# Fused latent cross attention and spline feed-forward, in float32: output weight loads issued earlier, more transposes into a second bank, and the third output product moved behind the query down projection

**Trace summary.** One profiled execution on the slowest core, in us unless ns is written; L12 is line 12 of the kernel. 1 busy time (PEld: TensorE's weight loads), 2 busy tenths in 40 slices (PEclk: granted clock), 3 DMA queues, 4 the chain that ended last, 5 costly groups with the idle time before them and its releaser, 6 DMA issues.

```text
span 3336.0 us, 41227 instructions
## 1 busy us (share of the span) xinstructions
PE 3014.7 (90%) x13886; PEld 2422.6 (73%) x13886; DVE 2173.8 (65%) x4546; ACT 1649.8 (49%) x3220; POOL 948.6 (28%) x685
## 2 busy tenths in 40 slices
PE   8899888999989999899999999899998999989985
PEld 6777766777767778777777777677776777867772
DVE  4555656777567766676666765677656777566676
ACT  3655625555355544555454553555525555354553
POOL 5345561112321133111411114111141112421126
PEclk9999989999999999999999999999999999999995
DMA  7555565445644555444654445654465545644422
GB/s 247 177 202 202 199 228 192 165 167 180 235 141 157 174 219 205 160 158 165 226 191 154 169 164 209 203 173 153 149 239 172 174 168 192 223 146 163 144 90 29
DMA packets 178303, 592.73 MB, mean 178 GB/s; under 512 B 38304, under 2 KB 52256, under 8 KB 141744
## 3 DMA queue, kind: packets, MB, share of 16 engines
q1 hardware_dynamic: 173024, 589.21, 50.9%
q0 software_dynamic: 5072, 0.88, 0.6%
HBM read 471.31 MB, written 85.14 MB: 167 GB/s over the span
## 4 chain that ended last, share of the span: by engine, by line
PE 57%; DVE 9%; DMA 5%; SPq 5%; issue 4%; ACT 4%; POOL 2%; ACTq 0%; DVEq 0%; POOLq 0%
PE psA L2480 7%; PE psC L2572 6%; PE psD L2555 5%; PE psE L2572 4%; PE psB L2489 4%; DMA w_o_product<-w_o_split 4%; SPq L714 4%; PE psT L2542 3%; PE psD L2500 3%; PE psA L2432 3%; PE psS L2516 2%; PE psS L2517 2%; PE psS L2529 2%; PE psS L2525 2%; PE psS L2526 2%
## 5 line engine op out<-in xcount | busy, mean ns | idle before, releaser
L1445 ACT ACTIVATE exps_ring<-exps_ring,neg_max 128x512 f32<-128x512 f32 x512 | 370.1, 723 | 422.2 <-DVE neg_max L1867 421.4
L1459 ACT ACTIVATE probsT_hi<-psT 128x512 fp32r<-128x512 f32 x472 | 281.4, 596 | 500.9 <-PE psT L2542 498.9
L2572 PE MATMUL psC<-w_o_product,attn_product 128*128 128x512 f32 x1260 | 376.3, 438 | 154.7 <-DMA w_o_product<-w_o_split 127.4
L1867 DVE CUSTOM_DVE_ANT_0 exps_ring<-psS,mask 128x512 f32<-128x512 f32 x512 | 352.5, 689 | 203.4 <-PE psS L2529 189.0
L1879 DVE TENSOR_TENSOR probsT_lo<-psT,probsT_hi 128x512 fp32r<-128x512 f32 x472 | 325.1, 689 | 211.9 <-ACT probsT_hi L1459 211.0
L2572 PEld LDWEIGHTS psC<-w_o_product,attn_product 128*128 128x128 f32 x1260 | 245.4, 207 | 210.5 <-DMA w_o_product<-w_o_split 132.4
L1451 ACT ACTIVATE exps_ring<-exps_ring,row_sum_inverse 128x512 f32<-128x512 f32 x512 | 368.1, 719 | 49.3 <-DVE row_sum_inverse L1873 48.3
L2542 PE MATMUL psT<-ident,exps_ring 128*128 128x128 f32 x1888 | 286.7, 274 | 35.3 <-DVE probsT_lo L1879 34.5
L2542 PEld LDWEIGHTS psT<-ident,exps_ring 128*128 128x128 f32 x1888 | 224.8, 140 | 124.7 <-issue 47.1
L2480 PE MATMUL psA<-q_c_hi,w_uq_ring 128*128 128x512 f32 x768 | 279.6, 420 | 6.2 <-DVE rope_term L1832 6.0
L2572 PE MATMUL psE<-w_o_product,attn_product 128*128 128x512 f32 x1008 | 272.3, 405 | 0.0
(11 more groups left out here) (486 smaller groups left out, 6629.9 us busy)
## 6 DMA issues: line engine op xcount, KB each, us to landing
w_o_product<-w_o_split SPq DMA_DIRECT2D x190, 1024.0 KB, 5.7
w_uq_ring<-w_uq_split SPq DMA_DIRECT2D x112, 384.0 KB, 3.1
w_o_split<-w_o_product SPq DMA_DIRECT2D x28, 1024.0 KB, 5.4
w_uk_ring<-w_uk_split SPq DMA_DIRECT2D x112, 256.0 KB, 2.7
w_uv_quad<-w_uv_split SPq DMA_DIRECT2D x28, 1024.0 KB, 7.0
w_qr_sorted<-w_qr_split SPq DMA_DIRECT2D x28, 768.0 KB, 4.2
x_stage<-in_x_dram SPq DMA_DIRECT2D x32, 512.0 KB, 5.7
x_stage<-in_ctx_dram SPq DMA_DIRECT2D x32, 512.0 KB, 4.6
```

The lines of the kernel that those rows point to most:

```text
L1445: act.activation(E[:, qt, :], E[:, qt, :], ACT.Exp, scale=-1.0, bias=mx[:, i % 2, qt:qt + 1], accum_out=rs[:, i % 2, qt:qt + 1]).then_inc( ...
L1459: act.activation(PT[0][:, :, qt * P:(qt + 1) * P], turn_bank(q, i, qt)[:, :].rearrange("p (c n) -> p c n", c=TT), ACT.Copy)\
L1867: dve.tensor_tensor_reduce(E[:, qt, :], psS[qt % 2][:, :], mask[:, qt, :], -SCALE, BIG, ALU.add, ALU.min, mx[:, i % 2, qt:qt + 1]).then_in ...
L2572: mm_ = pe.matmul(ps[:, :], operand_part(n, a)[:, i, u, :], WO[:, n % 2, o, i, :], start=i + a + o == 0 and not goes_on, stop=i + a == 2, ...
```

**Starting point.**

| | before |
|---|---|
| median of 3 runs | 3339.93 us (3334.79 to 3342.32) |
| the profiled execution, its own time | 3337.86 us |
| its span in the trace | 3336.0 us |
| mean granted clock of TensorE | 0.95 |
| busy TensorE | 3014.7 us, 90% |
| busy VectorE | 2173.8 us, 65% |
| busy ScalarE | 1649.8 us, 49% |
| busy GpSimd | 948.6 us, 28% |
| all DMA queues, mean | 178 GB/s |

**Reference program.**

```python
xn = layernorm(x)
kv_c, q_c = ctx @ W_kvc, xn @ W_dq
q_nope, q_rope = q_c @ W_uq, rope(q_c @ W_qr)
k_nope, v, k_rope = kv_c @ W_uk, kv_c @ W_uv, rope(kv_c @ W_kr)
scores = (q_nope @ k_nope.T + q_rope @ k_rope.T) / sqrt(192)
scores = where(token_id - 8 <= key <= token_id, scores, -1e30)
x = x + (softmax(scores) @ v) @ W_o
x = x + spline_ffn(layernorm(x))     # picks one of 64 tiles per token by signs, and adds a piecewise linear term
```

**Patch.**

- In batches 1 to 7 the load of the first output weights of a quad (`load_o(b, q - 1, 0)`) is issued ahead of the copies of the rotated queries (`stack_head`) instead of behind the first three of them and behind two other loads.
- `turn_in_e`: the first quad puts tiles (head 2, tile 3) and (head 3, tile 1) into bank psE too, and every later quad (head 0, tile 1). Two waits go with it: that transpose waits for the product in psE to be drained, and `values(kt=1)`, which uses psE, for VectorE's reading of the transposed tile. In the first quad head 2 is now in the late order, as head 1 was.
- At the end of a batch `down_q(b + 1)` stands ahead of the products j = 2 instead of behind them, `attend` ahead of the stage's second transposes, and VectorE's and ScalarE's programs are put in the matching order.
- `rope_lo` reads bank psA twice before it needs psB. The last quad's product 0 is added before its product 2.
- In batch 0, and at its end, raw output weights use other rooms (`room_w`, `room_x` by quad), and some loads and splits stand in another order (not shown below).

```diff
@@ -464,7 +469,9 @@
         KVW, DQW = DB * KVC // 2, DB * QC // 3
 
         def turn_in_e(q, i, qt):
-            return q == 0 and qt % 2 == 1 and (i < 2 or (i == 2 and qt == 1))
+            if q == 0:
+                return qt % 2 == 1 and i + qt < HQ + TT - 2
+            return i == 0 and qt == 1
 
         def turn_bank(q, i, qt):
             return psE if turn_in_e(q, i, qt) else psT
...
@@ -741,6 +750,8 @@
                     return
                 if not plain_quad(b, q):
                     load_qr(b, q, nxt)
+                if q > 0:
+                    load_o(b, q - 1, 0)
                 stack_head(b, q, 0)
                 ffn_loads(b, q)
                 if between is not None:
...
@@ -749,8 +760,6 @@
                 for i in range(1, HQ - 1):
                     stack_head(b, q, i)
                 load_uk(b, q, 2, (q, 0))
-                if q > 0:
-                    load_o(b, q - 1, 0)
                 stack_head(b, q, HQ - 1)
                 if q > 0:
                     load_o(b, q - 1, 1)
...
@@ -941,14 +949,17 @@
                     if not first:
                         weights(1)
                     load_xs(b + 1, 3)
+                    load_dq(b + 1)
                     if first:
                         weights(1)
                     weights(2)
-                    load_dq(b + 1)
                     load_xs(b + 1, 4)
-                    weights(3)
+                    if not first:
+                        weights(3)
                     load_xs(b + 1, 5)
                     load_kvc(b + 1)
+                    if first:
+                        weights(3)
                     weights(4)
                     load_xs(b + 1, 6)
                     load_xs(b + 1, 7)
...
@@ -1590,23 +1605,27 @@
                         uq_hi(*ahead, n_ahead, uq_raw, (q, i))
 
                     normalise(b, q, i, 1)
-                    late = q0 and i == 1
+                    late = q0 and 1 <= i <= 2
                     if late:
                         q_hi(b, q, i + 1)
                         k_hi(b, q, i + 1)
                     expo(b, q, i, 2)
-                    if q > 0 and i == 1:
-                        product_hi(b, q - 1, 3)
-                    if not head0 and not late:
+                    if i == 0 and not head0:
                         attended(b, *before)
                     if not late:
                         turned(b, q, i, 0)
+                    if q > 0 and i == 1:
+                        product_hi(b, q - 1, 3)
+                    if i > 0 and not late:
+                        attended(b, *before)
                     if q > 0 and i == 2:
                         product_hi(b, q - 1, 5)
                     if i == HQ - 1 and not plain_quad(b, q):
                         product_hi(b, q, 0)
                     if first and q > 0 and i < 2:
                         wo_hi(q - 1, (1, 3)[i])
+                    if first and i == HQ - 1:
+                        wo_hi(q, 0)
                     if head0:
                         values(b, 0, 0)
                     if first and ahead[0] < NQ:
...
@@ -1821,19 +1839,19 @@
                     dve.wait_ge(s_rlo, b * NQ + q)
                 dve.wait_ge(fullA, pos_a(b, q, 0) + 1)
                 c.do(dve.tensor_tensor(rt[:, :], psA[:, :], cosT[:, :], ALU.mult), wait=False)
-                dve.wait_ge(fullB, pos_b(b, q, 0) + 1)
                 if not (n == 0):
                     for i in range(HQ):
                         dve.wait_ge(s_stack[i], 64 * (b * NQ + q))
                 else:
                     dve.wait_ge(s_wuv, 16)
+                dve.tensor_tensor(rr[:, 1, :], psA[:, :], sinT[:, :], ALU.mult).then_inc(freeA, 1)
+                dve.wait_ge(fullB, pos_b(b, q, 0) + 1)
                 c.do(dve.tensor_tensor(rr[:, 0, :], psB[:, :], sinT[:, :], ALU.mult))
                 c.do(dve.tensor_tensor(rr[:, 0, :], rt[:, :], rr[:, 0, :], ALU.subtract))
-                dve.tensor_tensor(rt[:, :], psA[:, :], sinT[:, :], ALU.mult).then_inc(freeA, 1)
-                dve.tensor_tensor(rr[:, 1, :], psB[:, :], cosT[:, :], ALU.mult).then_inc(freeB, 1)
+                dve.tensor_tensor(rt[:, :], psB[:, :], cosT[:, :], ALU.mult).then_inc(freeB, 1)
                 dve.wait_ge(freeA, pos_a(b, q, 0) + 1)
                 dve.wait_ge(freeB, pos_b(b, q, 0) + 1)
-                c.do(dve.tensor_tensor(rr[:, 1, :], rt[:, :], rr[:, 1, :], ALU.add), wait=False)
+                c.do(dve.tensor_tensor(rr[:, 1, :], rr[:, 1, :], rt[:, :], ALU.add), wait=False)
 
             def q_lo(b, q, i):
                 dve.wait_ge(s_qhi, b * H + q * HQ + i + 1)
...
@@ -2185,28 +2203,28 @@
                     add_product(b, o - 1, 6, 1)
                     turned_lo(b, o, HQ - 1, 3)
                     norm_stats(b + 1, 2)
+                    stage_lo(b + 1, 0, False, 0)
+                    stage_lo(b + 1, 0, False, 1)
+                    norm_x(b + 1, 2)
                     product_lo(b, o, 1)
-                    stage_lo(b + 1, 0, False, 0)
-                    norm_x(b + 1, 2)
-                    stage_lo(b + 1, 0, False, 1)
+                    stage_lo(b + 1, 1, False, 0)
+                    stage_lo(b + 1, 1, False, 1)
                     norm_stats(b + 1, 3)
-                    stage_lo(b + 1, 1, False, 0)
+                    add_product(b, o, 1, 0)
                     norm_x(b + 1, 3)
-                    stage_lo(b + 1, 1, False, 1)
-                    add_product(b, o, 1, 0)
-                    product_lo(b, o, 2)
-                    add_product(b, o, 1, 1)
-                    product_lo(b, o, 3)
                     stage_lo(b + 1, 2, False, 0)
                     stage_lo(b + 1, 2, False, 1)
-                    add_product(b, o, 2, 0)
-                    stage_lo(b + 1, 3, False, 0)
-                    add_product(b, o, 2, 1)
                     add_product(b, o, 0, 0)
                     add_product(b, o, 0, 1)
+                    add_product(b, o, 1, 1)
+                    product_lo(b, o, 2)
+                    stage_lo(b + 1, 3, False, 0)
                     stage_lo(b + 1, 3, False, 1)
+                    product_lo(b, o, 3)
+                    queries_down(b + 1)
+                    add_product(b, o, 2, 0)
+                    add_product(b, o, 2, 1)
                     product_lo(b, o, 4)
-                    queries_down(b + 1)
                 if not last:
                     prologue(b + 1, b)
 
...
@@ -2495,6 +2513,8 @@
                 for kt in kts:
                     ps, full, free = values_bank(q, kt)
                     wait_free(free, pos_v(b, q, kt))
+                    if q > 0 and kt == 1:
+                        pe.wait_ge(s_ptlo, tile_no(b, q, 0, 1) + 1)
                     for c in range(CB):
                         for a, s in ((0, 0), (0, 1), (1, 0)):
                             mm_ = pe.matmul(ps[:, :], kvc[a][:, c, kt * P:(kt + 1) * P], wuv[:, s, c, :],
...
@@ -2538,6 +2558,8 @@
                 done = n - 1 if beside else n
                 if done > 0:
                     pe.wait_ge(s_ptlo, done)
+                if q > 0 and turn_in_e(q, i, qt):
+                    pe.wait_ge(freeE, pos_p(b, q - 1, 0, 1) + 1)
                 for c in range(TT):
                     mm_ = pe.transpose(ps[:, c * P:(c + 1) * P], E[:, qt, c * P:(c + 1) * P], ident)
                 mm_.then_inc(s_turn, 1)
...
@@ -2752,16 +2774,16 @@
                 product(b, o - 1, 6, 1)
                 turn_probs(b, o, HQ - 1, 3)
                 product(b, o, 0, 0)
+                attend(b, o, HQ - 1)
                 turn_stage(b + 1, 1, False)
                 product(b, o, 0, 1)
-                attend(b, o, HQ - 1)
                 turn_stage(b + 1, 2, False)
                 product(b, o, 1, 0)
                 product(b, o, 1, 1)
                 turn_stage(b + 1, 3, False)
+                down_q(b + 1)
                 product(b, o, 2, 0)
                 product(b, o, 2, 1)
-                down_q(b + 1)
                 turn_stage(b + 1, 0, True)
                 turn_stage(b + 1, 1, True)
                 product(b, o, 3, 0)
```

More of the change, by code:

```diff
@@ L264, in xattn_ffn_kernel, with room_w @@
         uv_raw = xT[:, 0:2, :]
-        room_w = bb[:, :].rearrange("p (i n) -> p i n", i=2)
+        beta_room = bb[:, :].rearrange("p (i n) -> p i n", i=2)
         def room_x(q):
-            return wroom3[:, 0:2, :] if q == NQ - 1 else xT[:, 0:2, :] if q == NQ - 2 else xs[:, :, 0:HALF]
+            if q == NQ - 1:
+                return wroom3[:, 0:2, :]
+            return (xs[:, :, 0:HALF], beta_room, xT[:, 0:2, :])[q]
+        def room_w(q):
+            return xs[:, :, 0:HALF] if q == 1 else beta_room
         def room_y(q, first):
@@ L278, in wo_source @@
                 return room_y(q, False)
-            return room_w if j == 5 else room_x(q)
+            return room_w(q) if j == 5 else room_x(q)
         room_last = xs[:, 1, :].rearrange("p (i n) -> p i n", i=2)
@@ L556, in load_xs @@
```

(53 more changed lines are left out.)

**Forecast.** TensorE was taken to bound the kernel, its large idle term the wait for a quad's first output weights. The sum was 3340 - 186 - 11 + 28 + 21 = 3192 us, 8 times in 10 between 3155 and 3250.

**After the run.** Run time went down by 5.6%.

The changed kernel takes 3152.20 us in the median of four runs (3149.14 to 3156.77), the kernel before 3341.12 us in as many of the same comparison: the ratio is 0.9438, with a 95% interval of 0.942 to 0.9456. That is 189 us less.

The account below looks back on a forecast made before the run.

Parts of the forecast that it names:

- main term: First output weights' load of a quad, batches 1 to 7: issued some 10 us earlier, nearly all of 127 us of waits goes.
- The clock's term: Behind 21 waits for output weights, TensorE at granted clock 0.50 loses 2.8 us each, 59 us in all, to be regained.
- the price of the copies, 28 us: Two later quads of each batch: scores may wait 2 us for copies of the rotated queries, 14 times, 28 us added.
- The lost time to catch up, 21 us: VectorE and ScalarE, which catch up during the wait, show small new waits, 1 us in each of 21 places, 21 us.
- The gain from the second bank, 11 us: Second transposes in psE take away a third of the 34.5 us of waits on psT, 11 us.
- The batch's end, put at nothing: Changed order at a batch's end: put at nothing, no gain or cost.
- its main terms of 186 us: Waits on the first output weights' load, 127 us, and slower clock behind them, 59 us: together 186 us gained.
- The 49 us subtracted for copies and catching up: New costs set against the gain: 28 us for scores waiting on copies, 21 us for VectorE's and ScalarE's new waits.

**Why the prediction was right in its main term and wrong in its range.**

**The main cause.** The kernel became 189 us faster (3341.12 to 3152.20 us) because the load of each quad's first output weights, 1 MB, is issued earlier in SyncE's queue, ahead of the copies of the rotated queries: 10 us earlier in the third and fourth quads of a batch and 17 us in the second. TensorE waited 127.4 us in 21 waits for these loads before and 0.5 us after. With this move alone the kernel took 3159.95 us, 177 us less than before; with everything else changed and the load left behind the copies it took 3321.37 us. This step of the forecast, that the issue moves by more than the longest wait of 9.1 us and so removes nearly all waiting, was right.

**The clock's term was right in kind and a little too large.** The forecast gave 59 us, 2.8 us behind each of the 21 waits, because TensorE was granted 0.50 (1.2 GHz) in the 6 us behind an idle time of 8.4 us. Between the kernel before and the one with the load alone moved, TensorE's busy time for the same matmuls fell by 51.0 us (3014.7 to 2963.7), 2.4 us for each. The Trainium skill, in "Advanced Engine Details and Errata", section "Clock Domains", states that the array's clock is gated to 1.2 GHz when idle; the trace agrees, with 0.50 behind 8.4 us of idle time and 1.00 at the same place after the change. The one size read was carried to all 21 places. It was one of the longer ones: behind the 21 waits the clock stayed at 0.50 for 3.0 to 6.0 us, 4.7 us in the mean, and half of that is 2.4 us. Short waits slowed nothing at once: with the load issued half the way earlier, the waits of up to 2.56 us had no slowed product behind them (1.64 to 1.71 us for six matmuls), and those of 4.7 us and more had one (2.92 us).

**The step that failed was the price of the copies, 28 us.** The forecast held that 1 MB ahead of the copies of the rotated queries delays them by 3 us, and charged 2 us in each of the 14 third and fourth quads for scores that wait for them. The delay came: the copies of a quad's first head had landed 6.1 us behind the issue of the first one (median) and not 3.9 us. The wait did not, because the scores that read them start 9.4 us behind that issue (1745.95 and 1755.37 us in one third quad), with two output products in between. That slack was in the trace of the kernel before as well (9.3 us, 1830.31 and 1839.62), and the forecast counted none. Its rows came from a second quad of a batch, where the slack is 6.4 us; there no product of the quad before is running, so the load is issued 7.5 us ahead of the copies and takes 6.5 us to land (median), and they are not delayed (3.9 us in the median, as before). In batches 1 to 7 no scores waited for copies, before or after the change. With another 1 MB put ahead of the copies such waits came to 4.6 us, and the kernel took 3157.48 us against 3152.97.

**The lost time to catch up, 21 us, did not come either.** VectorE and ScalarE were expected to show small new waits in each of the 21 places. With the load alone moved, the scores waited 8.6 us for the low part of the queries, as before, and the transposes 33.8 us in psT, against 34.5. VectorE was busy for 69% of the span. The changed kernel does show 29.4 us of waits on the queries' low part, which looks as if the forecast's term were there; but with the transposes of the second bank put back as before, and the load still in front, these are 8.6 us again.

**The gain from the second bank, 11 us, had the wrong sign.** The waits on psT did fall, from 34.5 to 9.7 us, but 26.6 us of waits of the values on the transposed tile in the same bank took their place, and 21 us of waits on VectorE's queries. With this part put back, and with it the orders of ScalarE and VectorE that go with it, the changed kernel took 3138.07 us, 15 us less. In batches 1 to 7 it is worth nothing that can be told from zero (370.3 and 369.9 us a batch). The loss is in batch 0, which took 419.5 us without it and 432.1 with it: the scores there waited 12.1 us for the queries' low part with it and 2.3 without, the values 6.3 us and none, and TensorE was busy for 4.8 us longer. One ScalarE operation that was moved in the same part is not the cause by itself (3152.01 us with it alone put back). The transposes and the orders were not put back one without the other, so which of them makes these waits is not shown.

**The batch's end, put at nothing, is worth 6.6 us**, in two terms that cancel in part. Its new order saves 4.2 us in a batch (374.1 and 369.9 us), and in batch 0, which it makes 10 us longer, it delays GpSimd, so that TensorE waits 16.2 us for the low part of one weight behind 29 us of masks. The order of the rotation, not priced at all, is worth 13 us (3166.33 us with it put back); 6.0 us of waits account for less than half of that, and the rest stays open.

**The sum.** 177 us for the load, 13 for the rotation and 7 for the batch's end, less 15 for the transposes, is 182 us. In the comparison in which the kernel after was measured again the whole change gave 182 us too (3334.79 to 3152.97), and 189 in the first one; what the other rooms of batch 0 give was not tried alone and cannot be told from this difference. The sum is a rough check, since the load was moved in the kernel before and the other parts were put back in the kernel after. Set against the forecast, its main terms of 186 us came to 178 (127.4 us of waits and 51.0 us of clock), its 11 us for the transposes to a loss of 15, and the parts that it put at nothing or left out to a gain of 20. These three differences take 14 us from the forecast gain of 148 us. The 49 us subtracted for copies and catching up, of which nothing came, add more than that: 148 less 14 plus 49 is 183 us.

**Range.** Its lower end of 3155 us left 37 us for good luck, less than the 49 us of costs that no row had shown as a wait. If both were zero the forecast's own sum is 3143 us, which should have been inside.

**What to carry to other kernels.**

In a queue that issues in program order, rank the transfers by when they are needed less how long they take. Here 1 MB went ahead of copies of 64 KB whose readers start 9.4 us behind their issue; they landed about 2 us later (6.1 for 3.9 us), and nothing waited for them. Before charging a new wait to such a move, read the slack at each kind of place where it acts, not at one: the time from the issue to the reader, less the time to landing. A second bank gained nothing here, since what else uses that bank needed it next. And a block of 29 us on a mostly idle engine, ahead of something short that the busiest engine waits for, was worth cutting open: with that, and with the transposes as before, the changed kernel became another 29 us faster (3124.25 us).

**What the runs showed of the hardware.**

An idle time of TensorE costs more than its length: over the 21 waits of 4.3 to 9.1 us each, 127.4 us of waiting came with 51.0 us of slower matmuls behind them. The loss did not grow further with the length: with waits of 6.2 to 9.9 us, 157.9 us in all, it was 43.1 us. Ten waits of 1.6 to 2.6 us left the next six matmuls at full speed (1.64 to 1.71 us).

The time that a load of 1 MB takes from issue to landing depends on what else is in flight. The 21 moved loads took 6.0 us (median) in their old place, 5.0 us behind all the copies, 5.9 us ahead of them, and 9.0 us in the middle, with copies and other loads behind and beside them at a DMA share of 1.02. Moving the load there, 5.7 us earlier, brought it in only 2.7 us earlier.
